# A top-k mask, three conditioned blocks and a final attention: ranking with the first norm inside it, and last-block heads summed by channels

**Trace summary.** One profiled execution on the slowest core, in us unless ns is written; L12 is line 12 of the kernel. 1 busy time (PEld: TensorE's weight loads), 2 busy tenths in 40 slices (PEclk: granted clock), 3 DMA queues, 4 the chain that ended last, 5 costly groups with the idle time before them and its releaser, 6 DMA issues. The chain is left out here.

```text
span 4037.8 us, 176331 instructions
## 1 busy us (share of the span) xinstructions
PE 3698.8 (92%) x69596; PEld 2779.1 (69%) x69596; DVE 2725.4 (67%) x10590; ACT 2164.3 (54%) x7481; POOL 480.0 (12%) x415
## 2 busy tenths in 40 slices
PE   3368888879999999999999998999999999999999
PEld 2235555554699999999999996565456546654664
DVE  8868788786677777777777776475367536753763
ACT  7538678667755555555555553453245325532542
POOL 1107356354000000000000000000100100010001
PEclk9989999999755555555555556999999999999999
DMA  2113133231000000000000003211221131023102
GB/s 84 50 51 112 51 92 99 59 121 32 4 6 6 6 6 6 6 6 6 6 6 6 6 6 138 78 47 43 111 89 37 42 153 57 27 84 125 42 16 94
DMA packets 114477, 203.42 MB, mean 50 GB/s; under 512 B 44140, under 2 KB 76908, under 8 KB 111992
## 3 DMA queue, kind: packets, MB, share of 16 engines
q1 hardware_dynamic: 114296, 201.00, 14.9%
HBM read 160.05 MB, written 32.52 MB: 48 GB/s over the span
## 5 line engine op out<-in xcount | busy, mean ns | idle before, releaser
L1565 PE MATMUL gru_sum_n<-gru_state_parts,w_hh_hi 128*128 128x8 f16 x8192 | 499.6, 174 | 0.0
L1555 PE MATMUL gru_sum_n<-gru_state_parts,w_hh_lo 128*128 128x4 f16 x8192 | 488.9, 168 | 0.0
L1555 PEld LDWEIGHTS gru_sum_n<-gru_state_parts,w_hh_lo 128*128 128x128 f16 x8192 | 376.5, 104 | 0.0
L1565 PEld LDWEIGHTS gru_sum_n<-gru_state_parts,w_hh_hi 128*128 128x128 f16 x8192 | 376.5, 104 | 0.0
L697 ACT ACTIVATE dit_prob<-dit_bank,dit_head_nbias 128x512 f32<-128x512 f32 x256 | 175.9, 687 | 351.9 <-DVE dit_head_nbias L715 351.5
L1698 DVE TENSOR_TENSOR_SCAN gru_n_in<-gru_reset_gate,gru_sum_n 128x32 f32<-128x32 f32 x1024 | 225.6, 220 | 54.8
L1555 PE MATMUL gru_sum_rb<-gru_state_parts,w_hh_lo 128*128 128x4 f16 x4096 | 261.2, 168 | 0.0
L1645 ACT ACTIVATE gru_reset_gate<-gru_r_in 128x8 f32<-128x8 f32 x512 | 111.1, 217 | 268.4 <-DVE gru_r_in L1694 268.4
L1565 PE MATMUL gru_sum_ra<-gru_state_parts,w_hh_hi 128*128 128x8 f16 x4096 | 254.1, 169 | 0.0
L1565 PE MATMUL gru_sum_za<-gru_state_parts,w_hh_hi 128*128 128x8 f16 x4096 | 254.1, 169 | 0.0
L1565 PE MATMUL gru_sum_zb<-gru_state_parts,w_hh_hi 128*128 128x8 f16 x4096 | 254.1, 169 | 0.0
(11 more groups left out here) (343 smaller groups left out, 12404.2 us busy)
## 6 DMA issues: line engine op xcount, KB each, us to landing
dit_w_qk<-w_qk_parts SPq DMA_DIRECT2D x64, 512.0 KB, 3.6
room<-w_parts SPq DMA_DIRECT2D x8, 4096.0 KB, 12.3
room<-w_v_parts SPq DMA_DIRECT2D x5, 4096.0 KB, 12.2
room<-w_out_parts SPq DMA_DIRECT2D x4, 4096.0 KB, 15.4
small_given_w<-in_L_cond_qkv_w SPq DMA_DIRECT2D x48, 256.0 KB, 3.1
w_qk_parts<-small_parts_w SPq DMA_DIRECT2D x32, 256.0 KB, 2.1
small_given_w<-in_L_cond_ffn_w SPq DMA_DIRECT2D x32, 256.0 KB, 3.7
w_parts<-small_parts_w SPq DMA_DIRECT2D x32, 256.0 KB, 2.4
```

Of the source, the lines that this page charges most:

```text
L1555: mm = pe.matmul(columns[:, j, 0], w_hh[1][:, k, c:c + P], parts[:, par, 0, k, :, LAST], start=opens, stop=False, skip_group_check=True)
L1565: mm = pe.matmul(columns[:, j], w_hh[0][:, k, c:c + P], parts[:, par, :, k, :, LAST], start=opens, stop=False, skip_group_check=True)
```

**Timings so far.**

| what | value |
|---|---|
| median of three runs | 4035.68 us |
| the profiled execution: its time, its span | 4039.63 us, 4037.8 us |
| PE, DVE, ACT, POOL busy in the span | 92%, 67%, 54%, 12% |
| threshold search and ties (DVE), until | about 204 us |
| tie ranking (DVE), from and to | 206.15 us to 257.8 us |
| first squares of block 1 (ACT L1043) | 262.14 us |
| last block, first scores of two units in sequence (PE L1807) | 2603.84 us, 2606.89 us |
| the same in the last head of a batch | 2753.21 us, 2755.21 us |
| last block, one batch after the other (ACT L2081 at the end of the heads) | 2747.17 us, 3126.51 us |

**Task.**

```python
# block 0: mask of the 5120 largest entries of each 512 x 512 matrix; ties go to the lower index
adj = (side * cond) * softmax(x, -1) * (1 / sqrt(512)); adj[diagonal] = -inf
x = x + zeros.at[top_k(adj.reshape(4, -1), 5120).indices].set(1.0)
# block 1: RMS norm, modulation by cond, 16 heads of 32 channels
xn = rms_norm(x, g_norm) * (1 + scale) + shift
q, k, v = split(xn @ W_qkv); o = softmax(rms(q) @ rms(k).T * 32**-0.5) @ v
x = x + (o + o @ W_out)
# block 2: GRU over the 512 rows
x = x + gru(cond, x)
# block 3: layer norm with adaLN, 16 heads of 128 channels, then an MLP
q, k, v = ((ln(x) * (1 + scale1) + shift1) @ qkv_w + qkv_b).reshape(B, T, 3, 16, 128)
att = softmax(q @ k.T * 128**-0.5) @ v
y = x + gate1 * (att.reshape(B, T, 2048) @ out_w + out_b)
x = x + y + gate2 * (gelu((ln(y) * (1 + scale2) + shift2) @ ffn_w1 + ffn_b1) @ ffn_w2 + ffn_b2)
```

**Change tried.** In the first phase the loops of the threshold search are written out. The low parts of the split weights are taken by GpSimd in three groups: four pieces after the first half of the search, the rest after its end; before, each followed its own load inside the search. The ranking scans with a minimum against the number of ties wanted, GpSimd takes the difference of neighbours in the scan, and VectorE adds it. The squares, the root, the normalised rows, their turning, the modulation and the split of batch 0 of block 1 are made beside and between the tiles of the ranking, where block 1 made them first thing before.

In the last block the division by the row sum is made on the f32 probabilities ahead of their turning, with a factor of 4096. A head is then summed with the channels on the partitions: the values are the stationary operand and the turned probabilities of all four tiles (512 columns) the moving one. The output of a head is split right away into `heads_T`, so the turning of the heads after the loop goes away. Parts of the output projection stand in the last two heads and in the tail. The waits, the places of buffers and the order of some weight loads are set anew to fit.

```diff
-def topk_phase(nc, X, const, x_in, side, cond, jobs, a, mod, room, given, dit_mod, gates_dram):
+    def low(self, pool, j):
+        _, hi, lo, _ = self.pieces[j]
+        pool.wait_ge(self.scaled, j + 1)
+        pool.tensor_tensor(lo, self.slot(j), hi, ALU.subtract).then_inc(self.lo_done, 1)
...
@@ -269,9 +286,9 @@
                 act.activation(lo[:, b, :], lo_of[:, b], ACT.Identity, scale=sign[:, b:b + 1],
                                bias=lo_shift[:, b:b + 1]).then_inc(lo_made, 1)
 
-            def split_beside(n):
-                if n < 2 * len(split.pieces):
-                    (split.high, split.scale)[n % 2](act, n // 2)
+            def split_beside(first, n):
+                if 0 <= n < 2 * split.SLOTS:
+                    (split.high, split.scale)[n % 2](act, first + n // 2)
 
             LO_FROM = 2
             for i in range(BITS + 1):
...
-                    split_beside(i - (LO_FROM + B))
+                    split_beside(0, i - (LO_FROM + B))
             for i in range(BITS + 1):
                 weigh_last(1, i)
-                if i:
-                    split_beside(i + (BITS - LO_FROM - B))
+                split_beside(split.SLOTS, i - (LO_FROM + B))
+            act.preload_act_table(ACT.Sqrt)
+            for j in range(2 * split.SLOTS, len(split.pieces)):
+                split.high(act, j)
+                split.scale(act, j)
             act.wait_ge(emb_ready, 1)
             act.wait_ge(emb_params, 50)
             for f in range(2 * KD):
                 act.activation(mod[:, f, :], emb_sum[:, f, :], ACT.Identity, scale=emb_scale[:, f:f + 1],
                                bias=emb_shift[:, f:f + 1]).then_inc(mod_made, 1)
             act.wait_ge(split.lo_done, len(split.pieces))
-            for i in range(6):
...
+            def square(n):
+                act.wait_ge(x_done, n + 1)
+                act.activation(squares[:], X[:, n, :], ACT.Square, accum_out=ss[:, n:n + 1]).then_inc(squared, 1)
+                act.wait_ge(squared, n + 1)
+
+            def row_out(i):
                 act.wait_ge(ada_rows, i + 1)
                 act.activation(row[:, i, :], row_sum[i % 2][0:B, :], ACT.Copy).then_inc(row_ready, 1)
+
+            row_out(0)
+            square(0)
+            row_out(1)
+            square(1)
+            square(2)
+            row_out(2)
+            square(3)
+            act.wait_ge(ms_made, 1)
+            act.activation(rstd[:, 0:TT], ss[:, 0:TT], ACT.Sqrt).then_inc(root_made, 1)
+            row_out(3)
+            act.wait_ge(rstd_made, 1)
+            for t in range(TT):
+                act.activation(xn[:, t, :], X[:, t, :], ACT.Identity, scale=rstd[:, t:t + 1]).then_inc(xn_made, 1)
+            row_out(4)
+            act.wait_ge(mod_made, 2 * KD)
+            for k in range(KD):
+                act.wait_ge(xn_turned, k + 1)
+                act.activation(y32[:, k, :], search_bank[k][:], ACT.Identity, scale=mod[:, k, 0:1],
+                               bias=mod[:, KD + k, 0:1]).then_inc(y_made, 1)
+            for k in range(KD):
+                act.wait_ge(y_made, k + 1)
+                act.activation(yh[:, k, :], y32[:, k, :], ACT.Copy).then_inc(yh_made, 1)
+            row_out(5)
+            for n in range(TT, 2 * TT):
+                square(n)
             act.wait_ge(ada_cols, 1)
             for i in range(4):
                 for f in range(KD):
                     act.activation(dit_mod[:, i, f, :], col_sum[:, i, f, :], ACT.Identity, scale=XS,
                                    bias=ada_shift[:, i, f:f + 1]).then_inc(dit_mod_made, 1)
+            for n in range(2 * TT, NT):
+                square(n)
 
         @block.gpsimd
         def _(pool):
...
@@ -310,7 +364,16 @@
                 for v in (first, last):
                     pool.affine_select(out=v, in_=v, compare_op=ALU.not_equal, fill=-3.0e38, base=0,
                                        pattern=[[0, v.shape[1]], [-1, P]], channel_multiplier=1).then_inc(diag_done, 1)
-            split.pool(pool)
+            for half in range(2):
+                pool.wait_ge((half_over, search_over)[half], 1)
+                for j in range(half * split.SLOTS, (half + 1) * split.SLOTS):
+                    split.low(pool, j)
+            for j in range(2 * split.SLOTS, len(split.pieces)):
+                split.low(pool, j)
+            for n in range(NT):
+                pool.wait_ge(ranked, n + 1)
+                r = rank[:, n % 2, :]
+                pool.tensor_tensor(eq[:, n, :], r[:, 1:D + 1], r[:, 0:D], ALU.subtract).then_inc(kept_found, 1)
 
...
-                with pe.Fori(0, (BITS - 1) // 3) as three:
-                    for more in range(3):
-                        search_pass(three * 3 + (base + 1 + more), False)
+                for i in range(base + 1, base + BITS):
+                    search_pass(i, False)
                 sum_up(1, base + BITS - 1)
...
@@ -370,6 +432,13 @@
                     mm = pe.matmul(row_sum[i % 2][0:B, :], c_T[:, k, :], ada[i % 4][:, k, :], start=(k == 0),
                                    stop=(k == KD - 1))
                 mm.then_inc(ada_rows, 1)
+                if i == 4:
+                    pe.wait_ge(xn_made, TT)
+                    for k in range(KD):
+                        for t in range(TT):
+                            mm = pe.transpose(search_bank[k][:, t * P:(t + 1) * P], xn[:, t, k * P:(k + 1) * P],
+                                              const["ident"][:])
+                        mm.then_inc(xn_turned, 1)
             pe.wait_ge(mod_made, 2 * KD)
             pe.wait_ge(row_ready, 4)
...
@@ -544,25 +611,39 @@
                     dve.tensor_scalar(eq[:, at(n), :], adj[:, at(n), :], thrf[:, at(b)], None,
                                       ALU.is_equal, ALU.add, accum_out=ties[:, at(n)]).then_inc(ties_counted, 1)
             dve.wait_ge(pref_ready, 1)
-            step(dve.tensor_copy(before[:].rearrange("p (b t) -> p b t", t=TT), pref[:]))
-
-            base = n_dv[0]
-            with dve.Fori(0, B) as b:
-                for t in range(TT):
-                    n = b * TT + t
-                    c = n * 3 + base
-                    r = rank[:, t % 2, :]
-                    flat = lambda v: v.rearrange("p o d -> p (o d)")
-                    xs, es = flat(X[:, at(n), :]), flat(eq[:, at(n), :])
-                    dve.tensor_tensor_scan(r, es, zeros[:], before[:, at(n)], ALU.add, ALU.add).then_inc(dv, 1)
-                    dve.scalar_tensor_tensor(out=xs, in0=flat(adj[:, at(n), :]), scalar=thrf[:, at(b)], in1=xs,
-                                             op0=ALU.is_gt, op1=ALU.add)
-                    dve.wait_ge(dv, c + 1)
-                    dve.scalar_tensor_tensor(out=r, in0=r, scalar=want[:, at(b)], in1=es,
-                                             op0=ALU.is_le, op1=ALU.mult).then_inc(dv, 1)
-                    dve.wait_ge(dv, c + 2)
-                    dve.tensor_tensor(xs, xs, r, ALU.add).then_inc(dv, 1)
-            n_dv[0] += 3 * NT
+            step(dve.tensor_tensor(before[:].rearrange("p (b t) -> p b t", t=TT), pref[:],
+                                   want[:].rearrange("p (b o) -> p b o", o=1).broadcast_to([P, B, TT]), ALU.min))
...
+            def rank_ties(n):
+
+                r, b = rank[:, n % 2, :], n // TT
+                dve.tensor_copy(r[:, 0:1], before[:, n:n + 1])
+                dve.tensor_tensor_scan(r[:, 1:D + 1], eq[:, n, :], want[:, b:b + 1].broadcast_to([P, D]),
+                                       before[:, n:n + 1], ALU.add, ALU.min).then_inc(ranked, 1)
+                dve.scalar_tensor_tensor(out=X[:, n, :], in0=adj[:, n, :], scalar=thrf[:, b:b + 1], in1=X[:, n, :],
+                                         op0=ALU.is_gt, op1=ALU.add).then_inc(dv, 1)
+                n_dv[0] += 1
+
+            def add_ties(n):
+                dve.wait_ge(kept_found, n + 1)
+                dve.wait_ge(dv, n_dv[0] - 1 if n < NT - 1 else n_dv[0])
+                dve.tensor_tensor(X[:, n, :], X[:, n, :], eq[:, n, :], ALU.add).then_inc(x_done, 1)
+
+            for n in range(NT):
+                rank_ties(n)
+                if n:
+                    add_ties(n - 1)
+                if n == TT + 1:
+                    dve.wait_ge(squared, TT)
+                    dve.tensor_scalar(ss[:, 0:TT], ss[:, 0:TT], 1.0 / D, NORM_EPS, ALU.mult, ALU.add).then_inc(ms_made, 1)
+                if n == TT + 2:
+                    dve.wait_ge(root_made, 1)
+                    dve.reciprocal(rstd[:, 0:TT], rstd[:, 0:TT]).then_inc(rstd_made, 1)
+                if n >= NT - KD:
+                    k = n - (NT - KD)
+                    dve.wait_ge(yh_made, k + 1)
+                    dve.tensor_tensor(yl[:, k, :], y32[:, k, :], yh[:, k, :], ALU.subtract)
+            add_ties(NT - 1)
             dve.wait_ge(row_ready, 6)
             dve.wait_ge(gate_b_loaded, 32)
             dve.tensor_tensor(row[:, 4:6, :], row[:, 4:6, :], gate_b, ALU.add).then_inc(gate_added, 1)
```

(252 more changed lines are left out.)

170 lines of the change are left out of this document (100 added, 70 removed).

**Predicted.** The prediction took VectorE to bound the first phase and, replacing TensorE, the last block's heads. Its sum, 4036 - 28 + 6, gave about 4014 us; it predicted 4015 us, range 3980 to 4060 us.

**After the run.** Run time went down by 0.51%.

The changed kernel took 4013.93 us (median of 5 runs, 4011.72 to 4015.43) against 4033.99 us (median of 5 runs of before, 4032.27 to 4038.71): ratio 0.9949, 95% interval 0.9938 to 0.996. That is 20 us faster. The profiled executions span 4037.8 us before and 4010.0 us after; the one of before was 5 to 6 us above its own median (4039.63 us), and block 1, from its first projection to the first product of the GRU's recurrence (`gru_sum_n`), took 782.3 us in it against 776.2 us after. With only the last block changed, and so with the same block 1 as before, a profile showed 777.3 us.

The account below looks back on a forecast made before the run.

Parts of the forecast that it names:

- 28 us gained in the first phase: First phase up to block 1's first projection: tail, ranking and search together gain about 28 us, all on the path.
- 6 us lost in the last block: Last block: VectorE's slower heads against the savings elsewhere, net plus 1 to 2 us a batch, about 6 us in all.
- 17 us after the ranking: End of first phase: norm, turning and split made beside the ranking let projections start about 17 us sooner after its end.
- the ranking, forecast 7 us shorter: Ranking: loses one of four operations a tile, about 0.6 of 3.2 us, gains four subtractions; 7 us net.
- about 5 us from moving GpSimd's splits out of the search: Search: two-element subtractions average 413 ns against 220 in quiet neighbours; moving the weight splits out gives perhaps 5 us.
- VectorE would become the bound at 3.3 us a unit: Last block's heads: VectorE waits for exp and row sum, about 3.3 us a unit against TensorE's 3.05.
- what the heads lose: Last block's heads: 60 x 0.26 plus the last head's four units at 3.7 instead of 1.8 us, about 23 us a batch.
- the scaling, forecast 0.5 us: Unit of the last block: normalisation of the probabilities on VectorE, like the 546 ns scalar operation, about 0.5 us.
- The last units, forecast at 3.7: Last head of a batch in the last block: its four units take 3.7 us each instead of 1.8.
- nearly 20 us a batch from turnings, projection and drain: Last block: turnings go, about 8 us; about 10 us of projection moves into the last heads; drain falls 4.6 to 3.
- the earlier load was put at 2 us: Last block: an earlier load of key and query weights may give 2 us a batch.
- The risk named: Last block: VectorE's chain comes to 3.5 us a unit, losing 60 us; kernel about 4065 us; no separate chance given.

**Why the time came out as forecast, though both parts of the sum were wrong.**

The forecast was 4015 us and the kernel took 4013.93 us. The sum behind it was 28 us gained in the first phase less 6 us lost in the last block. In the profiles the first phase gained 12.6 us and the last block 8.7: the one was put 15 us too high, the other 15 us too low, and that the two errors cancel is luck. Each half alone gains about 7.5 us (4026.2 us with only the first phase and block 1 changed, 4026.41 us with only the last block changed, against 4033.81 us).

**The main cause of the gain.** It has two sources. First, the norm, the turning and the split of block 1's first batch now stand inside the ranking: from the start of the first phase's last VectorE operation to the first projection it is 5.3 us where it was 22.6. After what the rest of the first phase gains and loses, the first projection comes 12.6 us sooner. (The moved norm was not tried without the other changes of the first phase.) Second, in the last block the query and key weights of heads 2 and 3 are loaded ahead of a 4 MB load and, in three of the four batches, of a 1 MB load, and not behind them. With these loads put back, and everything else changed, the kernel took 4022.74 us and its batches took 379.5 to 380.0 us, about those of before. The earlier load is worth about 9 us. The new order of the heads is worth nothing where no weights are late: the last batch, from its first scores to the end of the kernel, took 331.4 us before and takes 331.4 us now. With the weights late in both, the kernel with the new order took 3.5 us less (4022.74 against 4026.2 us), because less was lost to the wait.

**The first phase: tail right, ranking wrong.** The forecast had 17 us after the ranking, and it was 17.4. (Its three terms, 17, 7 and 5 us, add up to 29, not 28.) The step that failed is the ranking, forecast 7 us shorter and measured 11.3 us longer, for two reasons. (1) Taking one of four operations from VectorE saved nothing: the difference made by GpSimd holds up VectorE's addition, which takes 1.52 us and not 0.69. With the difference put on VectorE a tile takes 3.11 us, with GpSimd's help 3.34, and before it was 3.23. So the 9.6 us of 16 operations were not saved and 1.8 us were added. The Trainium skill, page SBUF — State Buffer, section SBUF: two separate sides, says that a VectorE operation with two SBUF inputs and a GpSimd operation that reads SBUF exclude each other, the later one blocking until the first has finished; the trace agrees, since the long addition (207.43 to 208.95 us) starts while GpSimd's operation runs (206.94 to 208.40 us) and ends 0.55 us after it. (2) VectorE waits 7.04 us in the middle of the ranking for squares of ScalarE, which makes them between row copies that wait for TensorE. With the two steps of the norm placed two tiles later the wait was 1.07 us, and the projection came 5.7 us sooner. The forecast never asked in what order ScalarE does its work.

**The search: the size right, the reason only in part.** The forecast had about 5 us from moving GpSimd's splits out of the search, and the first scan came 6.5 us sooner. The two-element subtraction did fall from 413 to 221 ns, about 12 us over its 62 times. But about 11 us came back where the splits went: four operations on the lower half of the key took 3.72 us each beside them and not 2.34, and the small operations right after the search held VectorE for 6.4 us and not 0.7. Most of the 6.5 us therefore comes from elsewhere in the search, whose loops were also written out. The two were not tried apart, so what each is worth stays open.

**What the first phase gave back.** The first projection came 12.6 us sooner, but with only this half changed the kernel gained 7.6. In that profile the last block, from its first scores to the end, took 1474.0 us against 1470.3, and the waits for late weights were 9.2 us against 6.6: the 4 MB load ahead of the weights took 13.4 to 13.7 us to land in the first three batches and had taken 12.2 to 12.3. Why is open. The earlier load takes these waits away: with both halves changed the last block took 1461.6 us, 12.4 less than with the first phase alone, where the last block alone gains 7.6 (1470.3 to 1462.7). That fits both halves together giving 20 us and not 15, but these are single profiles, and the intervals of the times don't settle it. The GRU's recurrence took 1413 to 1414.4 us in the profiles with the new first phase and 1412.4 and 1412.5 in the two without, yet nothing was lost by it: from its first product to the first scores of the last block it was 1504.4 to 1505.1 us, and 1504.8 and 1505.8 without.

**The last block: the mechanism right, the sizes off.** The forecast said that VectorE would become the bound at 3.3 us a unit, since it now waits for exp inside each unit. It does, at 3.23 us; with the scaling left out most units took 3.03 us (3.09 on average) and the kernel, in one run, 3983.93 us, so VectorE's order costs 30 us against TensorE's own pace. The term mis-sized most is what the heads lose: forecast 23 us a batch, measured 16.6 (185.5 to 202.1 us in the last batch, where no weights were late in either kernel). In the unit it is the scaling, forecast 0.5 us, which takes 0.40 us from its start to the next operation's. The Trainium skill, page VectorE: DVE Perf Modes, section Mode 2×_2P — use both read ports for one tensor, says that an fp32 operation with a scalar on SBUF data runs at twice the rate of one with two tensors; the trace agrees in the direction only, 0.49 us busy beside 0.69 us for the addition of two tensors of the same shape in the kernel with the difference on VectorE. The last units, forecast at 3.7, took 3.67 us. Outside the heads the forecast had nearly 20 us a batch from turnings, projection and drain, and it was 16.6: about 7 us of turnings gone (64 of 0.109 us each), about 8 us of output projection moved ahead of the last scores (36 matmuls of 0.216 us) where the forecast had 10, and the idle time of the drain. And the earlier load was put at 2 us in each of four batches, while the trial without it shows 2.8 to 3.5 us in the first three and nothing in the last. Together: what the heads lose the rest gains, and the earlier load is left over as the gain, where the forecast had 1 to 2 us lost a batch.

**The risk named** was a unit of 3.5 us, from slower semaphores and a slower normalisation. It did not come: from the start of the maximum to the end of the row sum the steps add up to 1.67 us where the trace of before had 1.68.

**What to carry to other kernels.**

Work handed to GpSimd beside VectorE was not free here, and splits moved out of one loop cost VectorE almost as much in the next place where they ran beside it; look at whether the neighbour's busy time grew, not at whether an operation went away. When a serial order is put onto one engine (maximum, wait for exp, scale), add up its steps from start to start in the trace before: that came within 0.1 us a unit here. And price each reordered load apart from the rewrite that it comes with: here, where no weights were late, the rewrite of the heads gained nothing, and the earlier load was the gain.

**What the runs showed of the hardware that was not expected.**

A VectorE addition of 128x512 f32 beside a GpSimd subtraction of the same shape took 1.52 us, alone 0.69 us, and small VectorE operations of 128x4 and 128x8 took up to 1.6 us beside GpSimd's splits after the search, 0.17 us in quiet. The multiplications of the probabilities by the values took TensorE the same with 512 columns a piece (3 in 0.65 us) as with 128 (12 in 0.67 us, 0.056 us apart), so giving TensorE longer operands won almost nothing by itself. A load of 512 KB issued 5 us behind one of 4 MB landed 8.2 us after its issue, and 10.9 us after it when a load of 1 MB stood between them.
